# A transformer's first mixture of experts on eight cores: ScalarE's x times sigmoid in place of tanh and two passes, the f16 split on two other engines, gates by tanh

## The chip, the cores and the metric

The kernel runs on all 8 cores of one Trainium2 chip. Each core takes one of the 8 sequences of the input (512 tokens of 128 features) and does the whole model on it; the cores don't talk to each other. The metric is the device time of the slowest core in microseconds. A core has TensorE (PE, matrix products into PSUM; PEld is its weight load), VectorE (DVE), ScalarE (ACT), GpSimd (POOL, which can't reach PSUM) and SyncE (SP, which here only issues transfers). The five have queues of their own and meet through semaphores.

## The reference

Two layers, with x of 512 tokens x 128 features per core. No tokens are dropped and every expert is computed for every token.

```
layer 0: h  = x + attention(layernorm(x))        16 heads of 8, rope, causal window of 128
         x1 = h + (silu(f @ w1) * (f @ w3)) @ w2  f = layernorm(h), hidden 352
         mixture 1, on n = layernorm(x1), 8 experts of hidden 256:
           p = softmax(n @ router); the best two, weights renormalised
           x2 = x1 + sum_e cw[e] * (silu(n @ m1[e]) @ m2[e])
layer 1: the same shape with local and strided attention, then
         mixture 2: 8 experts of one matrix each and a bias, best two gated by softmax
```

With two experts kept, the renormalised weights depend on the difference of the two best logits alone: 1/(1+exp(d)) and exp(d)/(1+exp(d)) with d = second minus first.

## The kernel before

**One written order.** All instructions follow one text, ORDER, a list of 651 steps such as `moe_up(0,3)` or `split_m1(2)`. Each engine runs through this list and emits those steps that it has a function for (`run`); a step that two engines know (`exp(L,J,i)` is the scores on PE and the exponential on ACT) is emitted on both. So the place of a step in ORDER is its place in the queue of its engine, and nothing else is scheduled. `done(step)` gives the semaphore value that a step leaves. SP's queue holds only the loads at the start and the four stores at the end, ACT's queue four loads at the start.

**Stages.** Tokens are worked on in halves H of 256 or tiles J of 128. To about 57 us: first norm, projections, rope, attention of layer 0 (`max` takes each row's maximum of the scores from PSUM on DVE, `exp`, `pv`), the gated feed-forward (`ffn_up`, `ffn_tanh`, `ffn_silu`, `ffn_gate`, `ffn_down`) of half 0. Then the first mixture, half 0 and half 1, 16 units of one expert on one half; the second half's feed-forward lies among the units of half 0. From about 101 us the attention of layer 1, and behind it the second mixture (`expert`, `weighed`, `joined`, `gated`) tile by tile.

**One unit of the first mixture.** `moe_up` (PE, L662): six products into one PSUM bank, [128 hidden x 2 x 256 tokens], weights and features as f16 pairs of a high and a low part, weights scaled by 64. `moe_tanh` (ACT, L842): tanh of half the bank, f32, into SBUF. `moe_gate` (DVE, L1092): (tanh + 1) times the bank, again from PSUM, gives hs, which is 128 times silu. `hidden_high` (ACT, helper line L749): hs rounded to f16. `hidden_low` (POOL, L1239): hs minus its f16 part, f16. `moe_down` (PE, L678): twelve products. `moe_scale` (DVE, L1103): two instructions, acc plus the gate's weight times the result. Banks, hs and the f16 pair are double: `moe_up` of unit u waits for `moe_gate` of u-2, `moe_gate` of u for `hidden_low` of u-2, `hidden_high` of u for `moe_down` of u-2.

**Gates.** For each tile: `best` (the eight best logits), `which` (their indices), `chosen` (two rows of ones and zeros), `below` (d, L1050), `gate_exp` (ACT), `gate_sum` (L1066), `gate_recip` (L1070), `gate_mix` (L1076), `gates` (cw, L1083). The second mixture has the same steps with first index 1.

**POOL besides.** It splits the expert weights into f16 pairs, in quarters (`split_m1`, `split_m2`) and halves (`split_we`); one such step is three instructions of 128x512, L1222 to L1224. It also takes the powers for the norms (`rstd`, `rstd_tile`), one of four block builds of the keys (`blocks_pool`), and `base`, `bias_pair`, `x2`.

**ScalarE's table.** Exp, Tanh, Identity and Copy are the functions in use; the trace has one table load, at 2.67 us.

## Time and profile before

| what | value |
|---|---|
| median of 3 runs | 157.5 us (155.33 to 158.06) |
| the profiled execution | 156.91 us |
| its span, slowest core (core 2) | 155.0 us; the other cores 149.5 to 154.3 |
| mean granted TensorE clock, core 2 | 0.966 of 2.4 GHz |
| busy over the span | PE 133.6, DVE 116.2, ACT 85.9, POOL 82.9 us |
| from first to last unit (61.85 to 100.3 us) | 38.45 us for 16 units |

The profiled execution's own time is 1.9 us more than its span; this is what lies before the first and after the last instruction. The difference between the cores is mostly when their input arrives and where the clock falls. Busy time of PE is modelled and not PE at its peak. The rows on which the prediction rests are in a section of their own below.

### The profile page before, as it was taken

How to read it: one execution, taken by the hardware profiler on the slowest of the kernel's cores; microseconds unless marked ns; L12 is line 12 of the kernel's file. 1: busy time of each engine (PE TensorE's matmuls, PEld its weight loads, DVE VectorE, ACT ScalarE, POOL GpSimd, SP SyncE). 2: the span in 40 equal slices, each digit the busy share in tenths (PEclk: the TensorE clock that was granted, in tenths of full speed). 3: DMA queues.
4: the chain of work that ended last, by engine and by line, in shares of the span. 5: the costliest groups of instructions: out<-in, count | busy, mean ns of one | idle time of the engine just before them, and what ended most of it. 6: DMA issues, size and time to landing. Idle time of an engine off the chain costs nothing.

```text
span 155.0 us, 5591 instructions; the slowest of 8 cores (149.5 to 155.0 us)
## 1 busy us (share of the span) xinstructions
PE 133.6 (86%) x2300; PEld 90.9 (59%) x2300; DVE 116.2 (75%) x352; ACT 85.9 (55%) x195; POOL 82.9 (54%) x132
## 2 busy tenths in 40 slices
PE   4929988899999996799879969889999999999960
PEld 1216435465878794588667747635666687795310
DVE  3124888998686856899995898897979756478584
ACT  3010591799554633774645667974979465661420
POOL 1239099918999992599934946930041021531640
PEclk9995999999999999999977999999999999999995
DMA  5799940000000000000000000000000000000001
GB/s 133 187 203 352 357 147 0 0 6 4 8 4 4 0 4 0 4 0 0 4 2 0 0 4 0 0 4 0 6 6 4 0 4 4 4 0 21 0 17 34
DMA packets 2892, 5.93 MB, mean 38 GB/s; under 512 B 426, under 2 KB 1706, under 8 KB 2604
## 3 DMA queue, kind: packets, MB, share of 16 engines
q1 hardware_dynamic: 2164, 5.09, 10.9%
q10 hardware_dynamic: 704, 0.49, 1.3%
q8 instruction: 18, 0.29, 0.8%
q14 instruction: 6, 0.05, 0.1%
HBM read 5.32 MB, written 0.26 MB: 36 GB/s over the span
## 4 chain that ended last, share of the span: by engine, by line
PE 59%; DVE 12%; POOL 11%; ACT 6%; issue 5%; DMA 5%; ACTq 0%; DVEq 0%
PE banks L585 11%; POOL moe_hidden_pair L1239 7%; PE banks L523 7%; PE banks L561 6%; DMA xin<-x_dram 5%; PE banks L724 4%; PE banks L533 3%; DVE maxima L966 3%; PE banks L733 2%; PE banks L566 2%; PE banks L662 2%; DVE acc L1103 2%; PE banks L722 2%; DVE nrm L912 2%; PE banks L471 1%
## 5 line engine op out<-in xcount | busy, mean ns | idle before, releaser
L966 DVE TENSOR_REDUCE maxima<-banks 128x3 f32<-128x480 f32 (+1 forms) x48 | 27.3, 594 | 4.8 <-PE banks L533 3.4
L818 ACT ACTIVATE probs<-banks 128x512 f32<-128x512 f32 (+1 forms) x36 | 20.3, 584 | 12.1 <-PE banks L566 6.2
L1239 POOL TENSOR_TENSOR moe_hidden_pair<-moe_hidden,moe_hidden_pair 128x512 f16<-128x512 f32 x16 | 18.4, 1161 | 9.2 <-ACT moe_hidden_pair L749 9.1
L523 PE MATMUL banks<-k_blocks,k_q_rows 96*32 96x480 f16 (+2 forms) x256 | 19.1, 305 | 1.4 <-DVE maxima L966 1.4
L1215 POOL TENSOR_SCALAR k_blocks<-k_q_rows,in_small 96x256 f16<-96x256 f16 x16 | 7.7, 498 | 18.8 <-ACT k_q_rows L749 18.8
L1193 POOL TENSOR_SCALAR ve<-mv 128x2 f32<-128x2 f32 (+1 forms) x16 | 3.1, 197 | 26.5 <-DVE mv L1005 16.8
L585 PE MATMUL banks<-probs,v_blocks 128*32 128x128 f32 (+3 forms) x448 | 16.9, 238 | 0.0
L585 PE MATMUL banks<-probs,own_sum 128*32 128x128 f32 (+3 forms) x448 | 16.6, 234 | 0.2 <-issue 0.2
L749 ACT ACTIVATE k_q_rows<-banks 96x512 f16<-96x512 f32 (+1 forms) x20 | 11.3, 587 | 7.1 <-PE banks L543 4.9
L678 PE MATMUL banks<-m_pair,moe_hidden_pair 128*128 128x128 f16 x192 | 13.6, 224 | 1.1 <-POOL moe_hidden_pair L1239 0.6
L561 PE MATMUL banks<-k_q_rows,k_blocks 104*128 104x128 f16 (+3 forms) x224 | 14.0, 198 | 0.7 <-ACT k_q_rows L749 0.4
L749 ACT ACTIVATE moe_hidden_pair<-moe_hidden 128x512 f16<-128x512 f32 x16 | 10.1, 631 | 6.3 <-DVE moe_hidden L1092 3.7
L678 PEld LDWEIGHTS banks<-m_pair,moe_hidden_pair 128*128 128x128 f16 x192 | 11.8, 100 | 3.0 <-issue 2.3
L662 PE MATMUL banks<-ft_pair,m_pair 128*128 128x256 f16 x96 | 13.6, 289 | 0.0
L561 PEld LDWEIGHTS banks<-k_q_rows,k_blocks 104*128 104x128 f16 x224 | 11.8, 97 | 1.9 <-ACT probs L818 0.7
L1092 DVE SCALAR_TENSOR_TENSOR moe_hidden<-moe_tanh,banks 128x512 f32<-128x512 f32 x16 | 10.8, 677 | 2.1 <-ACT moe_tanh L842 1.6
L585 PEld LDWEIGHTS banks<-probs,own_sum 128*32 128x32 f32 x448 | 12.0, 110 | 0.4 <-issue 0.4
L585 PEld LDWEIGHTS banks<-probs,v_blocks 128*32 128x32 f32 x448 | 10.7, 109 | 2.5 <-issue 1.1
L793 ACT ACTIVATE k_blocks<-k_q_rows,in_small 96x256 f16<-96x256 f16 x28 | 11.6, 498 | 0.2 <-DVE k_q_rows L948 0.2
L842 ACT ACTIVATE moe_tanh<-banks 128x512 f32<-128x512 f32 x16 | 9.4, 596 | 4.1 <-PE banks L662 3.8
L983 DVE RECIPROCAL denominators<-banks 128x128 f32<-128x128 f32 x8 | 7.6, 954 | 4.7 <-PE banks L585 4.7
L1194 POOL TENSOR_TENSOR rs<-ve,minus_half 128x2 f32<-128x2 f32 (+1 forms) x16 | 10.1, 630 | 1.3
(168 smaller groups left out, 304.6 us busy)
## 6 DMA issues: line engine op xcount, KB each, us to landing
in_m<-w_m SPq DMA_DIRECT2D x2, 1024.0 KB, 13.9
in_dense<-w_dense SPq DMA_DIRECT2D x1, 612.0 KB, 11.4
in_we<-w_we SPq DMA_DIRECT2D x1, 512.0 KB, 16.2
in_second<-w_second SPq DMA_DIRECT2D x1, 328.0 KB, 15.8
in_front<-w_front SPq DMA_DIRECT2D x1, 322.0 KB, 5.9
in_masks<-w_masks SPq DMA_DIRECT2D x1, 264.0 KB, 10.6
in_rope<-w_rope SPq DMA_DIRECT2D x1, 256.0 KB, 7.7
in_rope<-w_rope ACTq DMA_DIRECT2D x1, 256.0 KB, 10.2
```

The source lines that it names most:

```text
L523: pe.matmul(b[KB * j:KB * (j + 1), WIN * n0:WIN * (n0 + n)].rearrange("p (a b c) -> p a b c", a=n, c=KB), kq[0:PAIR, hg, 1, KB * qb:KB * ( ...
L561: pe.matmul(b[:, col:col + q], kd[0:ROWS, hg, PADB + kb].rearrange("p h k -> p (h k)"), kq[0:ROWS, hg, 1, P * J + q0:P * J + q0 + q], star ...
L585: mm = pe.matmul(b[KB * hg:KB * (hg + 1), P * half + q0:P * half + q0 + q], w, probs[:, n_fill % 3, col:col + q], start=(i == 0 and at == ...
L662: mm = pe.matmul(pair(2 + u % 2)[:, m], m1p[:, a, at:at + P], fp3[:, b, tok(H)], start=(n == 0), stop=(n == 2))
L678: mm = pe.matmul(bank(u % 2)[:, P * j:P * (j + 1)], hp[:, u % 2, a, m, P * j:P * (j + 1)], m2p[:, b, 2 * e + m], start=(m == 0 and n == 0) ...
L749: return act.activation(o, i, ACT.Copy)
L793: ins = act.activation(kd[0:PAIR, g, PADB + NBH * H:PADB + NBH * (H + 1), h, :], kq[0:PAIR, g, 0, tok(H)].rearrange("p (b k) -> p b k", k=KB),
L818: act.activation(probs[:, n_fill % 3, 0:n], bank(2 + n_fill % 2)[:, 0:n], ACT.Exp, scale=SCALE).then_inc(s_exp, 1)
L966: dve.tensor_reduce(mx[:, J, PB * f:PB * f + n], bank(n_fill % 2)[:, 0:WIN * n].rearrange("p (a b) -> p a b", a=n), AX.X, ALU.max).then_in ...
L1092: dve.scalar_tensor_tensor(hs[:, u % 2], mth[:, u % 2], 1.0, pair(2 + u % 2), ALU.add, ALU.mult).then_inc(s_hs, 1)
L1194: return pool.tensor_tensor(r[:, tiles], ve[:, n, tiles], minus_half[:, 0:tiles.stop - tiles.start], ALU.pow)
L1239: pool.tensor_tensor(hp[:, u % 2, 1], hs[:, u % 2], hp[:, u % 2, 0], ALU.subtract).then_inc(s_hlo, 1)
```

## The change

It replaces the functions of a unit, computes the gates in another form, and writes a new ORDER of 613 steps.

- `moe_silu` (ACT) writes hs = silu(bank/64) from PSUM in one pass, with the function Silu, which the kernel before doesn't use. `moe_tanh` and `moe_gate` are gone. It waits for `hidden_low` of u-2; `moe_up` of u waits for `moe_silu` of u-2.
- `hidden_high` moves to POOL: f16 of 128*hs, one tensor_scalar of 128x512, f32 to f16. `hidden_low` moves to DVE: one scalar_tensor_tensor, 128*hs minus the f16 part, both inputs in SBUF.
- A gate is 0.5 +- 0.5*tanh(d/2), so that no sum and reciprocal are needed: `gate_mix` is now three small DVE instructions that don't wait for ACT, and `gates` one. In the first mixture `below2`, `chosen2` and `gate_tanh2` do two tiles at once. `ffn_tanh` stays a tanh.
- The first Exp on ACT is emitted ahead of ORDER, and `ffn_up(0,0)` and `ffn_up(0,1)` get a wait for the last two maxima.

```diff
-            def moe_tanh(H, e):
+            def moe_silu(H, e):
                 u = E * H + e
                 act.wait_ge(s_mup, u + 1)
-                act.activation(mth[:, u % 2], pair(2 + u % 2), ACT.Tanh, scale=0.5 / WSCALE).then_inc(s_mth, 1)
-            def hidden_high(H, e):
-                u = E * H + e
-                act.wait_ge(s_hs, u + 1)
                 if u >= 2:
-                    act.wait_ge(s_y, u - 1)
-                copy(hp[:, u % 2, 0], hs[:, u % 2]).then_inc(s_hhi, 1)
+                    act.wait_ge(s_hlo, u - 1)
+                act.activation(hs[:, u % 2], pair(2 + u % 2), ACT.Silu, scale=1.0 / WSCALE).then_inc(s_hs, 1)
+            def gate_tanh2(H):
+                act.wait_ge(s_ls0, done("below2", H))
+                act.activation(ge[:, 0, til(H)], lead[:, 0, til(H)], ACT.Tanh, scale=0.5).then_inc(s_le0, 1)
-            def gate_exp(k, j):
+            def gate_tanh(k, j):
                 act.wait_ge(s_ls, done("below", k, j))
-                act.activation(ge[:, k, j:j + 1], lead[:, k, j:j + 1], ACT.Exp).then_inc(s_le, 1)
+                act.activation(ge[:, k, j:j + 1], lead[:, k, j:j + 1], ACT.Tanh, scale=0.5).then_inc(s_le, 1)
...
-            def gate_sum(k, j):
-            def gate_recip(k, j):
             def gate_mix(k, j):
-                d.wait("chosen", k, j)
-                dve.wait_ge(s_le, done("gate_exp", k, j))
-                d.mark(dve.scalar_tensor_tensor(mix[:, k, j], hit[:, k, j, 1], ge[:, k, j:j + 1], hit[:, k, j, 0],
-                                                ALU.mult, ALU.add), "gate_mix", k, j)
+                if k:
+                    d.wait("chosen", k, j)
+                else:
+                    d.wait("chosen2", j // 2)
+                half = 0.5 / (2.0 * WSCALE * WSCALE, WSCALE)[k]
+                first, second = hit[:, k, j, 0], hit[:, k, j, 1]
+                d.mark(dve.tensor_scalar(mix[:, k, j], second, half, None, ALU.mult), "gate_second", k, j)
+                d.wait("gate_second", k, j)
+                dve.scalar_tensor_tensor(both[:, k, j], first, half, mix[:, k, j], ALU.mult, ALU.add)
+                d.mark(dve.scalar_tensor_tensor(apart[:, k, j], first, -half, mix[:, k, j], ALU.mult, ALU.add), "gate_mix", k, j)
             def gates(k, j):
-                d.wait("gate_recip", k, j)
                 d.wait("gate_mix", k, j)
-                dve.tensor_scalar(cw[k][:, j], mix[:, k, j], gsum[:, k, j:j + 1], (1.0 if k else 0.5 / WSCALE) / WSCALE,
-                                  ALU.mult, ALU.mult).then_inc(s_cw, 1)
+                dve.wait_ge(s_le if k else s_le0, done("gate_tanh", k, j) if k else done("gate_tanh2", j // 2))
+                dve.scalar_tensor_tensor(cw[k][:, j], apart[:, k, j], ge[:, k, j:j + 1], both[:, k, j],
+                                         ALU.mult, ALU.add).then_inc(s_cw, 1)
-            def moe_gate(H, e):
+            def below2(H):
+            def chosen2(H):
...
+            def hidden_low(H, e):
                 u = E * H + e
+                dve.wait_ge(s_hhi, u + 1)
+                dve.scalar_tensor_tensor(hp[:, u % 2, 1], hs[:, u % 2], HSCALE, hp[:, u % 2, 0],
+                                         ALU.mult, ALU.subtract).then_inc(s_hlo, 1)
...
-            def hidden_low(H, e):
+            def hidden_high(H, e):
                 u = E * H + e
-                pool.wait_ge(s_hhi, u + 1)
-                pool.tensor_tensor(hp[:, u % 2, 1], hs[:, u % 2], hp[:, u % 2, 0], ALU.subtract).then_inc(s_hlo, 1)
+                pool.wait_ge(s_hs, u + 1)
+                if u >= 2:
+                    pool.wait_ge(s_y, u - 1)
+                pool.tensor_scalar(hp[:, u % 2, 0], hs[:, u % 2], HSCALE, 1.0, ALU.mult, ALU.mult).then_inc(s_hhi, 1)
```

The new ORDER, told by queue, as far as the prediction speaks of it (- before, + after):

```
POOL to rstd(2,0):
- rstd(0,1) base(0) clear_v blocks_pool(0,0,3) split_m1(3) base(1) bias_pair blocks_pool(0,1,3) split_we(0)
-   rstd_tile(1,0) split_m2(3) split_m1(1) rstd_tile(1,1) split_m2(1) split_m2(0) split_m1(0) split_m2(2) rstd(2,0)
+ rstd(0,1) clear_v blocks_pool(0,0,3) base(0) base(1) bias_pair blocks_pool(0,1,3) split_m1(3) split_m1(0)
+   rstd_tile(1,0) split_m2(3) split_m2(1) rstd_tile(1,1) split_m2(0) split_m2(2) split_m1(1) split_we(0) rstd(2,0)
POOL behind it:
- rstd_tile(1,2) rstd_tile(1,3) hidden_low(0,0) split_m1(2) hidden_low(0,1) hidden_low(0,2) split_we(1) ... x2(0) ...
+ rstd_tile(1,2) split_m1(2) rstd_tile(1,3) hidden_high(0,0) ... (x2(0) and split_we(1) after blocks_pool(1,1,3))
ACT, attention, second half:
- blocks_act(0,1,1) blocks_act(0,1,2) rows_act(0,1,3)     + blocks_act(0,1,1) rows_act(0,1,3) blocks_act(0,1,2)
PE, start of the mixture:
- turn_half(2,0) turn_tile(1,2) route_logits(0) out(0,3) moe_up(0,0)
+ turn_half(2,0) route_logits(0) turn_tile(1,2) moe_up(0,0) out(0,3)
ACT from there: + moe_features(0) features_tile(0,2) moe_silu(0,0) gate_tanh2(0) features_tile(0,3) moe_silu(0,1)
+   ffn_tanh(1,0) ffn_tanh(1,1) moe_silu(0,2) ffn_tanh(1,2) moe_silu(0,3) ... moe_silu(1,7) ... max_rows(1,0) exp(1,0,0)
PE, end:
- turn_tile(4,2) logits(2) out(1,3) expert(1,0) expert(1,1) expert(2,0) turn_tile(4,3) logits(3) expert(2,1) expert(3,0) expert(3,1)
+ turn_tile(4,2) expert(1,0) out(1,3) logits(2) expert(1,1) expert(2,0) turn_tile(4,3) expert(2,1) logits(3) expert(3,0) expert(3,1)
DVE, end:
- best(1,3) ... gated(1,0) ... gated(1,1) ... gated(1,2) gates(1,3) gated(1,3) gated(3,0) gated(3,4) gated(3,1) ...
+ best(1,3) ... gates(1,3) gated(3,0) gated(3,4) gated(3,1) gated(3,5) gated(1,0) gated(3,2) gated(1,1) gated(3,3) ...
```

## Rows read from the trace of the kernel before

**Rows 1.** Busy time by stretch, core 2: start:end, length, then busy us of each engine.
```profile
61.85:112.00 50.15, 43.85 (x587) 32.33 (x588) 45.21 (x137) 33.96 (x76) 29.43 (x36) 0.97 0.01 2
112.00:140.00 28.00, 27.80 (x700) 20.79 (x691) 19.45 (x64) 18.02 (x42) 7.39 (x17) 1.00 0.02 4
35.36:56.80 21.44, 20.99 (x485) 16.48 (x489) 15.58 (x40) 12.32 (x25) 20.52 (x31) 1.00 0.01 4
```

**Rows 2.** The chain that ended last, by engine (section 4 of the page).
```profile
PE 59%; DVE 12%; POOL 11%; ACT 6%; issue 5%; DMA 5%; ACTq 0%; DVEq 0%
```

**Rows 3.** Groups by line, 54 to 102 us: count, busy us, mean ns, idle before.
```profile
L749 ACT ACTIVATE moe_hidden_pair<-moe_hidden 128x512 f16<-128x512 f32 x16 | 10.1, 631 | 6.3 <-DVE moe_hidden L1092 3.7 <-PE banks L678 2.3
L842 ACT ACTIVATE moe_tanh<-banks 128x512 f32<-128x512 f32 x16 | 9.4, 596 | 4.1 <-PE banks L662 3.8
L793 ACT ACTIVATE k_blocks<-k_q_rows,in_small 96x256 f16<-96x256 f16 x8 | 3.3, 495 | 0.0
...
L1092 DVE SCALAR_TENSOR_TENSOR moe_hidden<-moe_tanh,banks 128x512 f32<-128x512 f32 x16 | 10.8, 677 | 2.1 <-ACT moe_tanh L842 1.6 <-POOL moe_hidden_pair L1239 0.3
```

**Rows 4.** Groups by line and form of POOL, whole span.
```profile
L1239 POOL TENSOR_TENSOR moe_hidden_pair<-moe_hidden,moe_hidden_pair 128x512 f16<-128x512 f32 x16 | 18.4, 1161 | 9.2 <-ACT moe_hidden_pair L749 9.1
...
L1222 POOL TENSOR_SCALAR m_pair<-in_m 128x512 f16<-128x512 f32 x8 | 4.9, 616 | 0.0
```

**Rows 5.** Timeline, POOL and DVE around 67 us: start, duration, instruction.
```profile
67.18 1.15 POOL L1224 TENSOR_TENSOR m_pair<-in_m,m_pair 128x512 f16<-128x512 f32 x1
67.42 2.05 DVE L1083 TENSOR_SCALAR cw<-mix,gate_sum 128x8 f32<-128x8 f32 x2
68.29 2.27 POOL L1239 TENSOR_TENSOR moe_hidden_pair<-moe_hidden,moe_hidden_pair 128x512 f16<-128x512 f32 x2
```

**Rows 6.** Durations (min/median/max) of four DVE forms, whole span.
```profile
L1083 DVE TENSOR_SCALAR cw<-mix,gate_sum x8: 223/231/1201, 67.4 to 148.3; 128x8 f32<-128x8 f32 x8
...
L1076 DVE SCALAR_TENSOR_TENSOR mix<-hit,gate_exp x8: 216/227/859, 65.1 to 147.5; 128x8 f32<-128x8 f32 x8
...
L1050 DVE TENSOR_TENSOR lead<-top x8: 127/156/751, 62.8 to 146.6; 128x1 f32<-128x1 f32 x8
...
L912 DVE TENSOR_SCALAR nrm<-acc,mv,rs x4: 344/552/1162, 88.2 to 103.6; 128x128 f32<-128x128 f32 x4
```

**Rows 7.** Timeline, one DVE form with and without POOL at work.
```profile
16.11 0.43 DVE L936 TENSOR_TENSOR k_q_pairs<-k_q,k_q_pairs 128x256 f16<-128x256 f32 x1
...
28.19 1.19 POOL L1252 TENSOR_SCALAR in_be<-in_be 2x1024 f32<-2x1024 f32 x1
28.41 1.25 DVE L936 TENSOR_TENSOR k_q_pairs<-k_q,k_q_pairs 128x256 f16<-128x256 f32 x1
```

**Rows 8.** Busy time by stretch, core 2; PEclk (granted clock) is third from the end.
```profile
79.50:83.00 3.50, 3.50 (x25) 2.79 (x25) 2.27 (x12) 1.37 (x4) 2.37 (x2) 0.51 0.00 0
```

**Rows 9.** Timeline of ACT: table load, the first mixture's start, the second attention's.
```profile
2.67 1.28 ACT L754 ACT_TABLE_LOAD   x1 [2.67 <-issue]
3.96 0.20 ACT L754 ACTIVATE warmed<-minus_half 128x1 f32<-128x1 f32 x1
...
62.71 1.25 ACT L842 ACTIVATE moe_tanh<-banks 128x512 f32<-128x512 f32 x2 [1.23 <-PE banks L662]
...
108.73 0.60 ACT L818 ACTIVATE probs<-banks 128x512 f32<-128x512 f32 x1 [0.57 <-PE banks L566]
```

**Rows 10.** Timeline: POOL's second block build, DVE's norm(2,0), PE's turn_half(2,0).
```profile
35.36 1.83 POOL L1215 TENSOR_SCALAR k_blocks<-k_q_rows,in_small 96x256 f16<-96x256 f16 x4 [3.72 <-ACT k_q_rows L749]
...
57.94 0.60 DVE L912 TENSOR_SCALAR nrm<-x,mv,rs 128x128 f32<-128x128 f32 x2 [0.39 <-POOL rs L1194]
...
59.35 0.44 PE L440 MATMUL banks<-in_ident,nrm 128*128 128x128 f32 x2
```

**Rows 11.** Timeline of DVE at the end.
```profile
149.63 0.35 DVE L1155 TENSOR_SCALAR h<-banks,cw 128x128 f32<-128x128 f32 x1 [0.51 <-PE banks L724]
...
150.68 0.86 DVE L1159 SCALAR_TENSOR_TENSOR a<-banks,cw,a 128x128 f32<-128x128 f32 x3
```

More of the change, by code:

```diff
@@ L160 @@
-    gate_recip(1,3) weighed(2,6) gated(1,2) expert(3,1) joined(2,5) weighed(2,7) gates(1,3) gated(1,3) joined(2,6)
-    gated(3,0) joined(2,7) gated(3,4) gated(3,1) gated(3,5) gated(2,0) gated(3,2) gated(2,1) gated(3,3) gated(3,6)
-    gated(2,2) gated(3,7) gated(2,3) gated(3,8)
+    half_aggr(0,1) turn_half(0,0) rstd(0,1) features(0,0) clear_v project(0,0) rope_k(0) warm(2) rope(0,0) rope_q(0)
+    high_k(0) low_k(0) rope(0,1) high_q(0) low_q(0) norm(0,1) spread(0,0,0) spread(0,0,1) spread(0,0,2)
```

194 lines of the change are left out of this document (95 added, 99 removed).

## The prediction

> **What bounds the kernel now.** I read four views in this order. Busy time by stretch [rows 1] comes first. From 112 to 140 us, in the second attention, PE is busy 27.80 of 28.00 us; the change leaves that stage's products as they are, so nothing is to be won there. From 61.85 to 112 us, the mixture and the start of the second attention, PE is busy 43.85 of 50.15 us, but DVE 45.21, the fullest of the four; DVE's idle time is 4.94 us, ACT's 16.2. The chain that ended last [rows 2] has 59% on PE, but 29% on DVE, POOL and ACT together: their steps are links between the products. Then the lines [rows 3, 4]: a unit goes from PE through tanh 0.60, gate 0.68, high half 0.63 and low half 1.16 us, 3.07 us between its two products. Last the timeline, for what DVE's busy time is made of. Two instructions on eight elements a partition start at 67.42 us and last 2.05 us together, until POOL's running instructions end [rows 5]; alone they take 0.23 each [rows 6]. So DVE is short of time in this stretch, and part of its busy time is waiting for POOL.
>
> **The rows on that wait.** The longest against the median or the shortest of the same form [rows 6]: the pair of cw 2.05 - 0.46 = 1.6 us, mix 0.859 - 0.227 = 0.63, lead 0.751 - 0.156 = 0.60, nrm 1.162 - 0.344 = 0.82; in sum 3.65 us in the stretch. The closest kin of the new `hidden_low`, an f32 and an f16 input from SBUF and an f16 output, takes 0.43 us with POOL at rest and 1.25 us when it starts 0.22 us into an instruction of POOL [rows 7]. The Trainium skill says the same in "GPSIMD Engine Reference" (Key points): POOL shares its SBUF interfaces with VectorE and contends with DVE instructions that have two SBUF inputs or run in a 2-port mode. By that rule, on which the trace agrees, the change puts 16 new instructions in harm's way.
>
> **The change part by part**, against the profiled execution (156.91 us, 0.6 under the median of 157.5).
>
> 1. *DVE's work per unit.* `moe_gate` goes, 16 x 0.677; it read PSUM and never waited for POOL. `hidden_low` comes, not in the trace: 0.68 us, as `moe_gate` has the same 512 elements. Work 0. Its wait: lower bound 0 (0.43 at rest [rows 7]), upper bound a whole `hidden_high`, 0.62 us [rows 4], so 0 to 9.9 us for 16. POOL in the stretch goes from 29.43 [rows 1] by -18.6 (low halves) + 9.9 (high halves, 16 x 0.62) - 4.8 (two splits of 0.62 + 0.62 + 1.16 moved out) to 15.9 us, a third of the time. A chance meeting costs a third of 0.31 = 0.10 us; half as much again, because the next high half may be ready just as the low half starts: 0.15 x 16 = **+2.4**.
> 2. *Old stalls.* The same small instructions remain open to them, but POOL is half as busy and its instructions half as long: a quarter stays, **-2.7** of 3.65.
> 3. *Gates.* Per tile of the first mixture, one small tensor_scalar and three scalar_tensor_tensor at about 0.22 replace sum, reciprocal, mix and cw at 0.15 to 0.23 each; two tiles at once save about 0.15 a tile. **0**.
> 4. *The chain.* Silu 0.60 (the ACTIVATE of the same tile [rows 3]), high half 0.62, low half 0.68: 1.90 in place of 3.07 us. DVE's idle time is waits on such chains; I let it shrink by the same share, 4.94 x (1 - 1.90/3.07) = **-1.9**. ACT gives up 10.1 us of copies, but had 16.2 us idle there: nothing by itself. New waits of `moe_silu` on `hidden_low` of u-2 hold `ffn_tanh` and `features` in ACT's queue; ACT's idle time covers them.
> 5. *The clock.* From 79.5 to 83 us core 2 was granted 0.51 [rows 8], that is 1.2 GHz, behind gaps of PE while it waited for the norm; 1.7 us of PE's time went there. Denser feeding may save half: **-0.85**. Bounds -1.7 and 0.
> 6. *Table loads.* Silu is new. A load takes 1.28 us and the ACTIVATE starts 0.01 us behind it [rows 9]. If one table holds Silu and Tanh there are two: at `moe_silu(0,0)` and at `exp(1,0,0)`. ACT stood idle 1.23 us ahead of the first (if the load needn't wait for the products it hides, +0.05; PE gets `moe_up(0,0)` ahead of `out(0,3)`, which covers a little more) and 0.57 ahead of the second: **+0.75**. Bounds 0 and 2.6.
>    The Trainium skill, "ScalarE: Activation LUTs" (What ACT_TABLE_LOAD costs), has about 1.28 us for the load and 1.38 more for a drain, 2.66 in all; the trace shows the first part only, at a moment with nothing to drain. By the Trainium skill this item would be up to 2.8 us larger, 158.4 in all.
> 7. *POOL's queue before the mixture.* From 35.36 to 56.80 POOL is busy 20.52 of 21.44 us [rows 1], and `rstd(2,0)` stands behind it. `base(0)` leaves an idle moment and pushes `split_m1(3)`, 2.4 us, into this stretch. Against it, `rows_act(0,1,3)` is moved past `blocks_act(0,1,2)`, four times 0.41 us in step (0.495 each, overlapping, 3.3 for eight [rows 3]), so the block build that waited 3.72 us for ACT [rows 10] starts 1.65 earlier. Left 0.75 us late; the norm is ready at 57.94 + 0.60 = 58.54 and PE turns it at 59.35 [rows 10], slack 0.81: **0**. What is late next is `hidden_high(0,0)`, behind `split_m1(2)`.
> 8. *The end.* `logits(3)` comes one `expert` later, but PE has been given `expert(1,0)` ahead of `out(1,3)` and is there earlier by as much. Four `gated` of tile 1 move behind `gates(1,3)`; each occupies DVE 0.26 us (0.86 for three [rows 11]), +1.04, of which the 0.51 us that DVE waited for PE [rows 11] covers half: **+0.5**. Shorter gates are inside that.
> 9. The other reorderings of both attentions, no `exp`, `max` or `pv` more or less: 0, give or take 1. No transfer is moved past another; SP's queue is untouched.
>
> Sum: 2.4 - 2.7 - 1.9 - 0.85 + 0.75 + 0.5 = **-1.8**, to 155.1 us in the profiled execution's terms, 155.7 from the median. I take **155.6 us**.
>
> **The rivals.**
> - *The chain was the bound and the port stays free* (0.25). `hidden_low` follows its own `hidden_high`, so POOL has often just finished. No waits (-2.4), no old stalls (-0.9), second load hidden (-0.7): 155.6 - 4.0 = 151.6. For it: POOL waited 9.1 us for ACT's high halves [rows 4]. Against: DVE is full without any wait of its own making.
> - *The port makes it slower* (0.10). One place: `hidden_low` on DVE. When PE and ACT run ahead, POOL starts the high half of u+1 the moment it ends that of u, and each low half waits all of it: 9.9 in place of 2.4, 155.6 + 7.5 = 163.1. It decides from about 0.45 us of wait each upward (1.8 + 2% of the time over 16, on top of 0.15). Against it: `hidden_high` also waits for `moe_down` of u-2, which is late when DVE is. (The rule of the Trainium skill on the shared interfaces, "GPSIMD Engine Reference", Key points, is this rival's mechanism.)
> - *The queue before the mixture gives it back* (0.15). The block build isn't earlier, `rstd(2,0)` is 2.4 late less 0.81 of slack: +1.6, 157.2, no change.
> - *Silu and Tanh don't share a table* (0.05), so the change doesn't do what it says in one pass. Ten loads in place of two, +10.2 us of ACT; half inside its 16.2 idle: 160.7. The one load before served Exp, Tanh, Identity and Copy, which speaks for broad tables.
> - Forecast 0.42, with a range of its own of 153.6 to 157.6; something else 0.03.
>
> **How the numbers follow.** Two per cent, about what a measurement can tell here, is 3.1 us: under 154.4 is faster, over 160.6 slower. Faster: the first rival 0.25 and a tail of the forecast 0.05, 0.30. Slower: the port 0.09, tables 0.03, 0.12. The rest 0.58. The range 151.0 to 159.4 takes in the forecast, the queue rival and most of the first (0.80 in all); it leaves out the port and most of the tables. A clock that falls elsewhere, or inputs that arrive late, move any of these by 1 us.
>
> **What the profile after would show.** Right: two more table loads of 1.28 us, ahead of `moe_silu(0,0)` and `exp(1,0,0)`; `hidden_low` at 0.68 where POOL is idle and longer where it works, median under 0.85; POOL busy about 16 us from the first unit to 112; DVE still the fullest there; cw near 0.23; `rstd(2,0)` within 1 us of 57. Wrong if `hidden_low` is mostly above 1.1 us, if there are ten loads, if PE at 1.2 GHz fills more of the mixture than before, or if DVE's idle time in the stretch stays at 5 us, since then it wasn't the unit's chain that it waited for.

## The result, and the profile after

The changed kernel took **165.64 us** (median of four executions, 164.82 to 166.9) against 157.42 (155.33 to 158.06) for the kernel before on the same chip: ratio **1.062**, 95% interval 1.047 to 1.077. It is slower, above the predicted range of 151.0 to 159.4 us, and in a direction to which 0.12 was given. Some executions of every kernel here run with one half of the chip at a lower clock; the ratios leave them out, and since a few of the profiles below are such ones, stages are read by the least of the eight cores as well as by their median.

The page of the profiled execution (164.82 us) first: span, busy time of each engine, the granted clock in 40 slices, the chain that ended last.

```profile
span 163.0 us, 5567 instructions; the slowest of 8 cores (157.8 to 163.0 us)
PE 136.5 (84%) x2300; PEld 92.2 (57%) x2300; DVE 116.2 (71%) x348; ACT 79.4 (49%) x179; POOL 74.7 (46%) x132
...
PEclk9978999999999999999959999999965999999996
...
PE 59%; DVE 16%; POOL 8%; ACT 6%; issue 5%; DMA 4%; POOLq 0%; ACTq 0%; DVEq 0%
```

ACT and POOL are 6.5 and 8.2 us less busy than before, and the end is 8 us later: taking that work away did not shorten the kernel. The chain has 4 points more on DVE than [rows 2]. The third row shows a clock that falls over two slices at three quarters of the span; before it stayed up there.

**Where the time went.** Both traces, cut at the same instructions, in us; first the median of the eight cores' stage lengths, then the least of the eight (a core whose clock stayed up; in the third line after, the clock fell on all eight cores, and the least has the shortest fall, 3.4 us).

| stage | before | after |
|---|---|---|
| first transpose to first moe_up | 51.22, 49.98 | 52.14, 52.10 |
| mixture: first moe_up to last moe_scale | 38.26, 37.88 | 40.05, 38.61 |
| to the first exp of tile 2 (second attention, first part) | 25.06, 25.06 | 30.91, 29.72 |
| to the last expert product | 23.09, 22.92 | 22.57, 22.57 |
| from there to the last gated (tail) | 3.17, 3.17 | 4.64, 4.63 |
| first transpose to last gated | 142.00, 139.91 | 150.93, 147.99 |

Six of the nine microseconds lie in the third line. The changed kernel's timeline of DVE and POOL there (core 1: start, duration, instruction, idle time before and who ended it):

```profile
112.83 0.86 DVE L954 TENSOR_SCALAR k_blocks<-k_q_rows,in_small 96x256 f16<-96x256 f16 x4
115.14 0.42 DVE L1123 TENSOR_REDUCE gred<-banks 128x64 f32<-128x256 f32 x1 [1.45 <-PE banks L687]
...
115.68 0.30 DVE L962 TENSOR_REDUCE maxima<-banks 128x1 f32<-128x160 f32 x1
116.02 2.25 DVE L969 TENSOR_SCALAR maxima_pairs<-maxima 128x16 f16<-128x16 f32 x1
118.18 0.64 DVE L962 TENSOR_REDUCE maxima<-banks 128x3 f32<-128x480 f32 x1
118.75 0.68 DVE L974 SCALAR_TENSOR_TENSOR maxima_pairs<-maxima,maxima_pairs 128x16 f16<-128x16 f32 x1
...
115.03 1.83 POOL L1219 TENSOR_SCALAR k_blocks<-k_q_rows,in_small 96x256 f16<-96x256 f16 x4 [10.31 <-ACT k_q_rows L750]
116.83 1.40 POOL L1271 TENSOR_TENSOR x2b<-acc,in_second 128x256 f32<-128x256 f32 x2
118.21 0.61 POOL L1226 TENSOR_SCALAR we_pair<-in_we 128x512 f16<-128x512 f32 x1
118.80 0.61 POOL L1227 TENSOR_SCALAR in_we<-in_we 128x512 f32<-128x512 f32 x1
...
119.49 0.38 PE L539 MATMUL banks<-in_identh,maxima_pairs 128*8 128x128 f16 x2 [2.76 <-DVE maxima_pairs L974]
```

Read from the top: the new order puts `g_peak` ahead of `max(1,1,5)` on DVE, and `g_peak` waits 1.45 us for `g_scores`. That brings `max_high(1,1)` to 116.02, when POOL has been in its block builds for 1 us and has, behind them without a gap, `x2(1)`, `x2(0)` and `split_we(1)` to come, the last two moved here by the change. An instruction on 16 elements a partition, 0.17 us before, lasts 2.25 us and ends as the second sum ends; the next of its kind takes 0.68. It is so on all eight cores (2.24 to 2.25 us). PE, which needs both for the maxima's transposes, stands 2.76 us. Busy time of the stretches behind (columns as in [rows 1]):

```profile
62.46:112.00 49.54, 42.40 (x503) 31.31 (x503) 40.69 (x131) 25.61 (x56) 16.90 (x30) 0.97 0.01 2
112.00:119.40 7.40, 4.61 (x139) 3.51 (x138) 5.92 (x14) 4.90 (x13) 4.37 (x8) 0.98 0.01 2
119.40:126.00 6.60, 6.51 (x92) 3.79 (x96) 4.67 (x10) 3.58 (x8) 1.16 (x2) 0.50 0.02 4
```

From 119.4 to 126 us the granted clock is 0.50, that is 1.2 GHz, with PE full: 6.6 us for 3.3 us of work. Gap 2.76 and clock 3.3 make the 6 us on this core. The gap is 2.75 to 2.77 us on every core; the clock fell on all eight, between 1.3 us before its end and 1.9 us behind it, for 3.4 to 13.7 us, and this is why the stage takes from 29.72 to 33.25 us. In [rows 1] the same work, 112 to 140 us, ran with PE 27.80 of 28.00 us busy at 1.00.

The first of these rows is the mixture and the start of the second attention, to be held against the first of [rows 1]: DVE is busy 40.69 of 49.54 us where it was busy 45.21 of 50.15, but PE only 42.40 where it had 43.85. DVE got 4.5 us of relief, and its idle time rose from 4.94 to 8.85 us. By what ended it: 2.1 us for PE's `moe_down` (1.0 before), 1.9 for POOL's half of a unit (0.3), 1.5 for the norms' powers on POOL (0.6), while the 1.6 us for `moe_tanh` fell away. The unit's three instructions by line (count, busy us, mean ns, idle before and what ended it; DVE's from 62.46 to 112 us, the other two over the span):

```profile
L1095 DVE SCALAR_TENSOR_TENSOR moe_hidden_pair<-moe_hidden,moe_hidden_pair 128x512 f16<-128x512 f32 x16 | 10.8, 688 | 2.0 <-POOL moe_hidden_pair L1246 1.9
...
L1246 POOL TENSOR_SCALAR moe_hidden_pair<-moe_hidden 128x512 f16<-128x512 f32 x16 | 9.9, 619 | 21.7 <-PE banks L676 20.5
...
L841 ACT ACTIVATE moe_hidden<-banks 128x512 f32<-128x512 f32 x16 | 9.6, 598 | 12.6 <-DVE moe_hidden_pair L1095 6.5
```

Every engine of the unit waits for another one of it: POOL 20.5 us for `moe_down` two units back, ACT 6.5 us for `hidden_low` two units back, DVE 1.9 for POOL.

The two extra table loads stand where they were expected:

```profile
62.93 1.28 ACT L841 ACT_TABLE_LOAD   x1
64.23 0.60 ACT L841 ACTIVATE moe_hidden<-banks 128x512 f32<-128x512 f32 x1
...
109.63 1.28 ACT L814 ACT_TABLE_LOAD   x1
...
110.93 0.60 ACT L814 ACTIVATE probs<-banks 128x512 f32<-128x512 f32 x1
```

### The profile page after: what moved, and what is told of

It reads as the page before. It is cut to its first block, busy times and chain, and to the rows that moved or that the text cites. A ratio compares the mean times of both kernels' runs of the same rounds, so it can differ in the third digit from the quotient of the medians.

```text
span 163.0 us, 5567 instructions; the slowest of 8 cores (157.8 to 163.0 us)
## 1 busy us (share of the span) xinstructions
PE 136.5 (84%) x2300; PEld 92.2 (57%) x2300; DVE 116.2 (71%) x348; ACT 79.4 (49%) x179; POOL 74.7 (46%) x132
## 4 chain that ended last, share of the span: by engine, by line
PE 59%; DVE 16%; POOL 8%; ACT 6%; issue 5%; DMA 4%; POOLq 0%; ACTq 0%; DVEq 0%
PE banks L581 11%; PE banks L557 6%; PE banks L519 5%; PE banks L676 5%; DMA xin<-x_dram 4%; DVE maxima L962 3%; PE banks L529 3%; PE banks L660 3%; PE banks L722 3%; POOL k_blocks L1219 2%; PE banks L623 2%; PE banks L562 2%; ACT k_q_rows L750 2%; POOL rs L1198 2%; DVE nrm L908 2%
## 5 line engine op out<-in xcount | busy, mean ns | idle before, releaser
L519 PE MATMUL banks<-k_blocks,k_q_rows 96*32 96x480 f16 (+2 forms) x256 | 20.2, 320 | 3.4 <-DVE maxima L962 1.9
L1246 POOL TENSOR_SCALAR moe_hidden_pair<-moe_hidden 128x512 f16<-128x512 f32 x16 | 9.9, 619 | 21.7 <-PE banks L676 20.5
L581 PE MATMUL banks<-probs,v_blocks 128*32 128x128 f32 (+3 forms) x448 | 17.5, 241 | 0.0
L841 ACT ACTIVATE moe_hidden<-banks 128x512 f32<-128x512 f32 x16 | 9.6, 598 | 12.6 <-DVE moe_hidden_pair L1095 6.5
L557 PE MATMUL banks<-k_q_rows,k_blocks 104*128 104x128 f16 (+3 forms) x224 | 14.7, 204 | 0.8 <-ACT probs L814 0.5
L1095 DVE SCALAR_TENSOR_TENSOR moe_hidden_pair<-moe_hidden,moe_hidden_pair 128x512 f16<-128x512 f32 x16 | 10.8, 688 | 2.0 <-POOL moe_hidden_pair L1246 1.9
L519 PEld LDWEIGHTS banks<-k_blocks,k_q_rows 96*32 96x32 f16 x256 | 6.9, 96 | 9.2 <-issue 6.2
```

Of the source, the lines that this page charges most:

```text
L519: pe.matmul(b[KB * j:KB * (j + 1), WIN * n0:WIN * (n0 + n)].rearrange("p (a b c) -> p a b c", a=n, c=KB), kq[0:PAIR, hg, 1, KB * qb:KB * ( ...
L557: pe.matmul(b[:, col:col + q], kd[0:ROWS, hg, PADB + kb].rearrange("p h k -> p (h k)"), kq[0:ROWS, hg, 1, P * J + q0:P * J + q0 + q], star ...
L581: mm = pe.matmul(b[KB * hg:KB * (hg + 1), P * half + q0:P * half + q0 + q], w, probs[:, n_fill % 3, col:col + q], start=(i == 0 and at == ...
L1095: dve.scalar_tensor_tensor(hp[:, u % 2, 1], hs[:, u % 2], HSCALE, hp[:, u % 2, 0], ALU.mult, ALU.subtract).then_inc(s_hlo, 1)
```

## The experiments

In all of them a short diff is against the kernel named in the sentence before it; stage lengths are read from the traces as in the table above.

### Order or unit: four runs on one chip

**e1: the new functions in the old order.**

```
-ORDER = the changed kernel's
+ORDER = the old one, with moe_tanh -> moe_silu; moe_gate, gate_sum, gate_recip taken out
```

> The changed kernel's functions (Silu, high halves on GpSimd, low halves on VectorE, gates by tanh) in the order of the kernel before: every step keeps its old place, the two single steps of a pair of tiles take the place of the second. Theory ORDER (the time was lost by the reordering, above all in the second attention, 110 to 125 us): 156.5 to 160, that is the old time with 1.3 to 2.6 us for two table loads and something back for the shorter chain. Rival UNIT (the new division of a unit's work and the loads cost it): 163 to 166, as the changed kernel.

Measured 164.14 us, ratio 1.030 (1.006 to 1.055). Theory ORDER expected 156.5 to 160 and fell; the rival named the size right. But the place differs from the changed kernel's: from the last moe_scale to the end it is as before (25.21 to the first exp of tile 2, 3.17 in the tail), and the loss is in the mixture, 44.60 us on the least core (37.88 before). The first moe_up comes at 49.94 us on the least core, as before (49.98; 52.10 in the changed kernel). With the new unit the old order doesn't fit the mixture, and it fits the rest better than the new one.

**e2: the changed kernel with the old second half.**

```
 ... blocks_act(1,0,2)            # up to here the changed kernel's order
+half_stats(3,1) ...              # from here on the old one
+hidden_high(0,3) split_we(1)     # and these two into the mixture, as before
+hidden_high(1,3) x2(0)
```

> The changed kernel with the old order from half_stats(3,1) on (the second attention and the tail), x2(0) and split_we(1) back at their old places in the mixture; all before that as in the changed kernel. By the marks of the two traces the stage from there on took 7.3 us more (8.9 of 8.9 at the end against 1.6 at the last moe_scale). Theory ORDER: 158.5 to 160.5. Rival UNIT: 164 or more.

Measured 162.74 us, ratio 1.027 (1.011 to 1.043), between the two. The first part of the second attention is back at 25.55 us (from 29.72), the tail at 3.17 (from 4.63): that the second half's order cost this is shown. The mixture got longer, 42.82 us in place of 38.61. Its timeline (core 1) shows why:

```profile
72.06 0.62 POOL L1246 TENSOR_SCALAR moe_hidden_pair<-moe_hidden 128x512 f16<-128x512 f32 x1 [2.36 <-PE banks L676]
72.64 0.62 POOL L1226 TENSOR_SCALAR we_pair<-in_we 128x512 f16<-128x512 f32 x1
73.22 1.05 POOL L1227 TENSOR_SCALAR in_we<-in_we 128x512 f32<-128x512 f32 x1
74.35 1.16 POOL L1228 TENSOR_TENSOR we_pair<-in_we,we_pair 128x512 f16<-128x512 f32 x1
75.48 1.20 POOL L1246 TENSOR_SCALAR moe_hidden_pair<-moe_hidden 128x512 f16<-128x512 f32 x2
...
76.13 1.08 DVE L1095 SCALAR_TENSOR_TENSOR moe_hidden_pair<-moe_hidden,moe_hidden_pair 128x512 f16<-128x512 f32 x1 [1.82 <-POOL moe_hidden_pair L1246]
```

`split_we(1)` stands for 2.8 us between two high halves that are now links of each unit. DVE waits 1.82 us for the next one, and then `hidden_low` itself takes 1.08 us (0.68 at rest) beside a high half on POOL. This one place is some 2 of the 4.2 us; e5 takes the split and the sum away together.

**e3: GpSimd's followers moved out of the way.**

```
+rstd(3,1) x2(0) x2(1) split_we(1)     # were behind blocks_pool(1,1,3)
```

> The changed kernel with x2(0), x2(1) and split_we(1) moved, on GpSimd, from behind blocks_pool(1,1,3) to behind rstd(3,1), where GpSimd stands idle for 10.3 us; nothing else. Theory PORT (max_high(1,1), 2.25 us, and max_split(1,1), 0.68, wait on VectorE while GpSimd runs four block builds, two sums and a split without a gap; PE then stands 2.76 us and its clock falls): max_high waits only for the block builds, so 1 to 1.5 us back, max_split 0.5, and 0.5 to 1 of clock: 162.5 to 164. Rival QUEUE (the loss is the wait for g_scores, 1.45 us, that g_peak puts ahead of max(1,1,5), and the changed order of PE): 165 to 166.

Measured 161.42 us, ratio 1.015 (1.001 to 1.028): by the medians of two measurements 4.2 us under the changed kernel. Theory PORT (162.5 to 164) holds and was sized too small. `max_high(1,1)` takes 0.43 us and `max_split(1,1)` 0.16 (core 1):

```profile
111.74 0.42 DVE L1123 TENSOR_REDUCE gred<-banks 128x64 f32<-128x256 f32 x1 [1.45 <-PE banks L687]
...
112.62 0.43 DVE L969 TENSOR_SCALAR maxima_pairs<-maxima 128x16 f16<-128x16 f32 x1
...
111.63 1.84 POOL L1219 TENSOR_SCALAR k_blocks<-k_q_rows,in_small 96x256 f16<-96x256 f16 x4 [7.35 <-ACT k_q_rows L750]
```

The first part of the second attention is 26.83 us on the least core (29.72), although `g_peak` still waits its 1.45 us. It would be 0.8 less, but the sums now stand beside `norm(3,1)`, a fault that e10 shows.

**e4: the global keys' steps at their old places.**

```
-g_keys blocks_dve(1,1,0) rows_act(1,1,3) g_peak max(1,1,5) ... g_scores ... max_high(1,1)
+blocks_dve(1,1,0) rows_act(1,1,3) max(1,1,5) ... max_high(1,1) g_keys ... max(1,2,1) g_scores g_peak
```

> The changed kernel with the three steps of the global keys at their old places: g_keys behind max_high(1,1), g_scores behind max(1,2,1) on PE, g_peak behind that. VectorE then reaches max(1,1,5), max_high(1,1) and max_split(1,1) before GpSimd starts blocks_pool(1,1,3) and its followers. Theory PORT and theory QUEUE both expect the PE gap of 2.76 us gone: 161 to 162.5. If neither is right (the loss is elsewhere in the order of PE): 165 to 166.

Measured 160.25 us (ten executions), ratio 1.021 (1.013 to 1.028): 5.4 us under the changed kernel, and a little under the 161 to 162.5 expected. The intervals of e3 and e4 overlap, so neither can be called the faster. DVE and POOL on core 1:

```profile
114.27 0.17 DVE L969 TENSOR_SCALAR maxima_pairs<-maxima 128x16 f16<-128x16 f32 x1
...
115.32 0.17 DVE L974 SCALAR_TENSOR_TENSOR maxima_pairs<-maxima,maxima_pairs 128x16 f16<-128x16 f32 x1
...
115.38 1.83 POOL L1219 TENSOR_SCALAR k_blocks<-k_q_rows,in_small 96x256 f16<-96x256 f16 x4 [10.31 <-ACT k_q_rows L750]
117.18 1.41 POOL L1271 TENSOR_TENSOR x2b<-acc,in_second 128x256 f32<-128x256 f32 x2
```

POOL does the same 5.6 us of work in a row; DVE passed a moment earlier, so nothing waits, and on no core does the clock fall between 95 and 140 us: 25.65 us to the first exp of tile 2. Each of e3 and e4 takes away one of the two conditions, lateness on DVE and a long row on POOL, and either gives most of the loss back (on the least core 2.9 and 4.1 of the 4.7 us). That settles the second attention.

### The mixture: four runs on the next chip

**e5: the mended order**, from e2:

```
-hidden_high(0,3) split_we(1) ... hidden_high(1,3) x2(0)
+rstd(3,1) x2(0) split_we(1)
```

> As the run with the old second half, but x2(0) and split_we(1) go, on GpSimd, behind rstd(3,1) and not into the mixture. Theory QUEUE OF GPSIMD (in that run the four microseconds of split_we(1) stood between two high halves, which are now links of the unit's chain: the last moe_scale came 3.45 us later than in the changed kernel): those 3.45 us come back, less some 0.5 that split and sum take from the second attention's start: end 144.5 to 145.5 us behind the first transpose by the median core, against 147.45; 159 to 160.5. Rival ORDER OF PE (the old second half simply fits worse behind the new first half): no gain, 162 to 163.

Measured 160.89 us, ratio 1.031 (1.019 to 1.043). The end lies at 145.30 us behind the first transpose by the median core, as expected (the time is 0.4 us over the expected 159 to 160.5); the mixture is back at 38.61 us, and 0.7 us is paid in the stage behind it (6.77 from the last moe_scale to the second tile's first maximum, 6.06 in e2). So far everything by stages adds up, and the kernel is still 3.3 us over the one before by the median core.

**e6: no table loads.**

```
-act.activation(hs[:, u % 2], pair(2 + u % 2), ACT.Silu, scale=1.0 / WSCALE)
+act.activation(hs[:, u % 2], pair(2 + u % 2), ACT.Tanh, scale=1.0 / WSCALE)
```

> As the mended order, with Tanh in place of Silu in the sixteen units: the values of the mixture are wrong, the shapes, engines and waits the same, and both extra table loads of 1.28 us fall away. Theory LOADS ON THE PATH: the first delays moe_silu(0,0), for whose products PE was ready 1 us earlier, the second exp(1,0,0): 1 to 2 us under the mended order. Rival HIDDEN: the mixture has slack behind its first unit, within 0.3 us of the mended order.

Measured 160.35 us, ratio 1.022 (1.014 to 1.030). By stage, least core against e5: mixture 38.62 against 38.61, second tile's first maximum to first exp of tile 2 19.35 against 19.50. The first load costs nothing, the second 0.15 us: HIDDEN. (The medians of e5 and e6 differ by 0.5 us, but their intervals overlap.)

**e7: four buffers** for `moe_hidden` and `moe_hidden_pair`.

```
-hs ... [P, 2, 2, TH];  act.wait_ge(s_hlo, u - 1);  pool.wait_ge(s_y, u - 1)
+hs ... [P, 4, 2, TH];  act.wait_ge(s_hlo, u - 3);  pool.wait_ge(s_y, u - 3)
```

> As the mended order, with four buffers instead of two for moe_hidden and moe_hidden_pair: moe_silu(u) then waits for hidden_low(u-4), hidden_high(u) for moe_down(u-4). Theory RING (with two buffers ScalarE, GpSimd and PE wait for one another in a ring: GpSimd stood 20.5 us for moe_down of u-2, ScalarE 6.5 for hidden_low of u-2): 1.5 to 3 us under the mended order, the stretch from the first moe_down to the last moe_scale 28.5 to 30 us in place of 31.6. Rival ORDER (PE's and VectorE's written order is what the units wait in, these waits are only where the lateness shows): within 0.5 us of the mended order.

Measured 161.13 us, ratio 1.029 (1.019 to 1.039): no faster. The mixture is 37.43 us on the least core, 1.2 less than with two buffers, under what RING expected, and the median core gives half of it back in the next stage (26.91 in place of 26.29 us), where the clock fell on four of eight cores.

**e8: the new functions in the old order, split and sum out of the mixture**, from e1:

```
-ffn_gate(1,2) split_we(1) ... hidden_high(1,3) x2(0)
+rstd(3,1) x2(0) split_we(1)
```

> The new functions in the old order, as in the first run, but x2(0) and split_we(1), on GpSimd, behind rstd(3,1). Theory QUEUE OF GPSIMD: in the old order too the split stands ahead of a high half; 3 to 3.5 of the 5.9 us come back that the mixture lost against the kernel before: 160 to 161. Rival: the mixture in the old order loses by the place of the low halves on VectorE; then under 1 us comes back, 163.

Five executions, 162.88 to 171.41 us; no ratio. By the trace the mixture takes 43.14 us on the least core against 44.60 in e1, and 43.46 against 46.19 by the median. So 1.5 us came back, or 2.7 by the median, between the rival's 1 and the 3 to 3.5 of the theory: most of what doesn't fit in the old order is neither the split nor the sum. e5 has the same functions and both at the same places, and its mixture takes 38.61, so the other 4.5 us are the order of the steps. In e1 ACT stood 20.4 us for `hidden_low` of an earlier unit (6.5 in the changed kernel), which points at its place on DVE; moving it alone was not tried.

### What paces the mixture: four runs

**e9: the first attention in the old order too**, from e5:

```
+clear_keys begin ... turn_half(2,0) recip(0,3)     # the old order up to here
 moe_features(0) ...                                # the mended one from here
```

> As the mended order, but the first attention too in the old order: everything ahead of moe_features(0) stands as in the kernel before, the mixture as in the changed kernel, the rest as in the mended order. Theory SUM OF STAGES (each stage's length is its own): moe_low(0) at 50.1 us behind the first transpose by the median core in place of 52.2, the mixture 40 us as in the changed kernel, the second half 52.8: end 143 to 144, time 158 to 160, still 1 to 2 over the kernel before. Rival: the mixture's units wait for GpSimd's splits, which the old order puts elsewhere, and the 1.5 us are lost again: end 145.

Measured 162.98 us, ratio 1.044 (1.017 to 1.071). The mixture is 38.67 us on the least core, as in e5, so the rival's 1.5 us weren't lost again; but on six of eight cores the clock fell between 28 and 43 us, and the end lies at 146.93 us in place of 143 to 144. Whether the first attention's gain adds up can't be told from it. e15 takes it up again.

**e10: high halves on ScalarE**, from e7 (four buffers).

```
-# @block.gpsimd
-pool.tensor_scalar(hp[:, u % 4, 0], hs[:, u % 4], HSCALE, 1.0, ALU.mult, ALU.mult)
+# @block.scalar, same place in the order
+act.activation(hp[:, u % 4, 0], hs[:, u % 4], ACT.Copy, scale=HSCALE)
```

> As the run with four buffers, but ScalarE writes the high half, straight behind its Silu, and GpSimd has no part in a unit. Theory HANDOFF (the new unit goes through four engines, and GpSimd's other work, norms and splits, stands in the chain): a unit's chain loses one passage between engines; the stretch from the first moe_up to the last moe_scale, 39 us there, falls to 37 to 38. Rival VECTORE (VectorE's written order and its 85% load set the pace of the mixture): 39 us again, within 0.5.

Measured 159.77 us, ratio 1.022 (1.003 to 1.040). The mixture takes 36.82 us on all cores, 0.6 under e7's least, 2.3 under its median and 1.1 under the kernel before: HANDOFF. But from 95 to 112 us four of eight cores lose what it won. First core 1, whose clock stayed up, then core 7, whose clock fell (columns as in [rows 1]):

```profile
98.55 1.32 DVE L916 TENSOR_SCALAR nrm<-acc,mv,rs 128x128 f32<-128x128 f32 x2 [0.34 <-POOL rs L1206]
...
98.49 0.72 POOL L1271 TENSOR_TENSOR x2b<-acc,in_second 128x256 f32<-128x256 f32 x1
99.18 0.61 POOL L1234 TENSOR_SCALAR we_pair<-in_we 128x512 f16<-128x512 f32 x1
...
100.02 0.41 PE L436 MATMUL banks<-in_ident,nrm 128*128 128x128 f32 x2 [0.79 <-DVE nrm L916]
```

```profile
98.00:101.00 3.00, 2.18 (x20) 0.81 (x20) 2.65 (x5) 1.46 (x6) 2.92 (x5) 0.79 0.00 0
101.00:104.00 3.00, 3.00 (x14) 1.42 (x10) 1.35 (x5) 0.30 (x2) 0.72 (x1) 0.50 0.00 0
104.00:108.00 4.00, 4.00 (x40) 1.89 (x42) 2.51 (x4) 3.34 (x6) 0.00 (x0) 0.50 0.02 6
```

The mend had its own fault: the sum behind `rstd(3,1)` runs just when DVE norms with the result of `rstd(3,1)`, and the pair of instructions takes 1.32 us. PE stands 0.79 to 0.82 us for it on every core.

**e11 and e12: half of a low half, half of a high half** (from the third unit on; mended order, two buffers).

```
-hidden_low:  hp[:, u % 2, 1], hs[:, u % 2], HSCALE, hp[:, u % 2, 0]
+hidden_low:  the same with [..., 0:128] of 256 tokens          # e11
+hidden_high: the same with [..., 0:128] of 256 tokens          # e12
```

> As the mended order, but from the third unit on hidden_low works on half of its elements (the other half of the low values is stale): 14 times some 0.30 us less of VectorE and of the chain. Theory VECTORE (its time sets the mixture's pace): last moe_scale 3 to 4 us earlier than the 92.45 of the mended order. Theory CHAIN (the sum of a unit's steps sets it): 1.5 to 4, and the next run shows the same. Rival FIXED (neither; the norms' chain and PE's order set it): under 1.

> As the mended order, but from the third unit on hidden_high works on half of its elements (the other half is stale): 14 times some 0.25 us less of GpSimd and of the chain, nothing less of VectorE. Theory CHAIN: last moe_scale as much earlier as in the run with half of the low halves, 1.5 to 3.5 us. Theory VECTORE: under 1 us here and 3 to 4 there. Rival FIXED: under 1 in both.

Mixture on the least core: 37.33 us (e11) and 37.10 (e12), against 38.61: 1.3 and 1.5 less (two executions with a median of 160.79 us, and one of 160.64; no ratio). Taking time from POOL, which is a third busy, helps as much as taking it from DVE: CHAIN for both in kind, VECTORE refuted. But a low half took 0.42 in place of 0.68 us and a high half 0.40 in place of 0.62, 3.6 and 3.1 us for 14 units, of which 35 and 49% arrived; so the chain paces some of the units and not all.

### One part at a time, and the best version found

**e13: e10 with the sum and the split moved once more.**

```
+rstd(3,0) x2(0) ... x2(1) split_we(1)
```

> As the run with the high halves on ScalarE, but on GpSimd x2(0) goes back to its old place behind rstd(3,0), and split_we(1) behind x2(1) in the second attention, where PE has a queue of products. Theory NORM (behind rstd(3,1) the sum x2(0) made the second half of norm(3,1) wait, 1.32 us for the pair of instructions against 0.60; PE stood 0.79 us for it, and on four of eight cores its clock then fell for 3 to 5 us of time): first to second tile's maxima 5.0 to 5.3 us in place of 6.06 on every core, no clock under 0.9 in the slices from 95 to 115; end 140 to 141.5 behind the first transpose, 155 to 157: level with or a little under the kernel before. Rival FIT (the clock falls there because the new mixture ends with less work for PE): the clock still falls on some cores, 158 to 160.

Measured 157.06 us (twelve executions), ratio 0.995 (0.989 to 1.001). DVE's norm on core 1:

```profile
98.51 0.60 DVE L916 TENSOR_SCALAR nrm<-acc,mv,rs 128x128 f32<-128x128 f32 x2 [0.33 <-POOL rs L1206]
```

From the first tile's to the second tile's first maximum it takes 5.34 us (5.00 before, 6.06 in the mended order); no core has a clock under 0.9 between 95 and 115 us; the end is at 141.41 us by the median core. Theory NORM. The mixture, which has its sum back, takes 37.21 us, 0.4 more than in e10.

**e14: Silu alone.** ScalarE writes Silu and the high halves, GpSimd the low ones, in the old order:

```
-dve.scalar_tensor_tensor(hs, mth, 1.0, pair(2 + u % 2), ALU.add, ALU.mult)      # moe_gate
-act.activation(mth[:, u % 2], pair(2 + u % 2), ACT.Tanh, scale=0.5 / WSCALE)
+act.activation(hs[:, u % 4], pair(2 + u % 2), ACT.Silu, scale=1.0 / WSCALE)
```

> One part alone, in the old order: ScalarE writes x times its sigmoid by Silu and, as before, the high halves; the low halves stay on GpSimd; moe_gate falls away; gates by tanh, two tiles at once; four buffers for moe_hidden, which takes the place of the two of moe_tanh and two of moe_hidden. The low halves are kept unscaled, as before. Theory CHAIN (a unit's steps in series set the pace): they fall from 3.07 to 2.39 us, 16 units at about 1.8 us each lose 2 to 4 us, less the first table load: first moe_up to last moe_scale 36.5 to 38.5 in place of 39.45, time 154.5 to 157. Rival SLACK (the old order was fitted to the old chain, and the waits go elsewhere): 39 to 40, 157 to 158.5. Rival GPSIMD (its low halves at 1.16 us and its splits are the pace): 39 to 41.

Five executions, 158.12 to 160.77 us, on a chip where the kernel before had 156.64 to 167.71: no ratio. The mixture is 37.28 us on the least core (37.88 before) and 38.55 by the median (38.26): of the 2 to 4 us of theory CHAIN at most 0.6 arrived, nearer to SLACK. The rest is within 0.2 us of before. Dropping `moe_gate` in this order is worth 0.6 us on the least core, and by the median nothing.

**e15 and e17: e13 with the first attention in the old order**, the edit of e9 made on e13.

> As the run with the high halves on ScalarE and GpSimd's sum and split cleared, but with the first attention in the old order, everything ahead of moe_features(0). On cores whose clock stays up the first moe_up then comes at 50.4 us behind the first transpose and not at 52.1. Theory SUM OF STAGES: 1 to 1.8 us less, 154.5 to 156. Rival CLOCK (in the old order of the first attention the clock falls on more cores between 27 and 40 us, and the slowest of eight sets the time, as in the run where this was first tried): 157 to 160.

> The same kernel as the run before last, in five rounds against the kernel before, since four executions a side gave 155.9 against 157.4 and no interval. Theory SUM OF STAGES (on cores whose clock stays up it ends at 138.5 to 139.3 us behind the first transpose, the kernel before at 139.9 to 142.2): 1 to 1.5% faster, ratio 0.985 to 0.992. Rival CLOCK (the slowest core's clock takes it back): 0.995 to 1.01.

e15: 155.91 us (154.71 to 157.3) against 157.37 (155.08 to 158.13) on the same chip. e17, the same kernel measured again: ratio **0.986**, interval 0.972 to 0.9995, from two executions a side (155.64 and 155.91 us against 157.12 and 157.96). The first moe_up comes at 49.27 us on the least core (52.13 in e13), 51.82 by the median, since the clock still falls on some. So this version is level with the kernel before or up to 1.4% faster; an interval that just leaves out 1, from so few executions, doesn't settle which. Against the changed kernel it is some 7% faster (0.986 over 1.062, two measurements).

**e16: the changed kernel with only `hidden_high` on ScalarE.**

> The changed kernel with one function moved: hidden_high on ScalarE in place of GpSimd, same order, two buffers. Theory TWO LOSSES (second attention 6 us by its order, mixture about 2 by the passage through GpSimd): first moe_up to last moe_scale 37.5 to 38.5 us in place of 40.2, the second attention as bad as before, 163 to 164.5. Rival: ScalarE, whose queue now holds the high halves behind other work, gives nothing: 165 to 166.

Measured 163.55 us, ratio 1.040 (1.023 to 1.056). The mixture is 37.11 us on the least core (38.61), 37.12 by the median (40.05); the second attention is as bad as ever (29.81), `max_high(1,1)` again 2.25 us. TWO LOSSES: the mixture's went away and the second attention's stayed.

## Why the prediction was wrong

**Step 9, the reorderings, failed, and with it the forecast.** "No transfer is moved past another" was true, and so was that in 112 to 140 us "nothing is to be won". But steps were moved past one another on POOL and DVE, and a stage in which PE is 99% busy has much to lose. The prediction had the row of the mechanism, [rows 7], and put the cost of `x2(0)`, `x2(1)`, `split_we(1)` and `g_peak` under "0, give or take 1". In that stage it measured 4.7 us on the least core and 5.9 by the median, of which the second table load is some 0.15. The error was to price a moved step by its own length and its queue, and not by what DVE meets while POOL runs it. e3 and e4 show both conditions. The new order of the first attention, in the same step, cost up to 2.1 us more (item 7).

**The reading of the mixture, "so DVE is short of time in this stretch", failed too.** The prediction said itself what would refute it: DVE's idle time staying at 5 us. It went to 8.85, and DVE, busy 40.69 us, is no longer the fullest there (PE 42.40). Item by item:

1. *hidden_low's waits, +2.4:* 0. Duration 0.69 us in the mean (0.75 the longest), as at rest: it starts when its own high half has ended, and POOL waits for PE then. The second rival was right on the mechanism and wrong on the place: waits of DVE for POOL made the kernel slower, in `max_high(1,1)` and `max_split(1,1)`. The rule of the Trainium skill ("GPSIMD Engine Reference", Key points) cited there names DVE instructions with two SBUF inputs; the trace agrees for `max_split(1,1)`, which has two, 0.68 us for 0.17. `max_high(1,1)`, 2.25 for 0.17, has one, and whether it runs in a 2-port mode no run here shows.
2. *Old stalls, -2.7:* they shrank nearly as said. In core 1's mixture the first two cw take 0.22 us each and the next two 0.35 together; left are lead once at 0.59 and two norm pairs at 0.99 and 0.95. The rows had missed some: before, the norm pairs at 76.35 and 88.18 us took 1.42 and 1.84, and 0.60 is the time of a pair alone. The time won went into waits.
3. *Gates, 0:* nothing measured against it; in the tail they are in item 8.
4. *The chain, -1.9:* from the start of the activation to the end of the low half a unit took 4.88 us before and 3.52 after (medians over 128 units), 1.36 less where 1.17 was said; the waits between its instructions stayed at 1.7 us in the mean. What failed is the step from chain to stage: a shorter unit did not make 16 units shorter. In place of 1.9 us won, the mixture lost 0.7 on the least core and 1.8 by the median. On the least core the ring of two buffers costs 1.2 us (e7) and the passage through POOL 1.5 (e16), both together 1.8 (e10); without the passage the mixture is 0.8 us shorter than before (e16), so the passage is more than the whole loss there.
5. *The clock, -0.85:* a loss. In the mixture the clock fell to 1.2 GHz on six of eight cores, on four before; the prediction had named that as a sign of being wrong. A mixture with such a stretch takes 40.0 to 40.3 us in place of 38.6, which is most of what the median core lost there.
6. *Table loads, +0.75:* both came, at the places said, and cost 0.0 and 0.15 us (e6, on the mended order). The Trainium skill's "ScalarE: Activation LUTs" has 1.28 us and a drain of 1.38; the trace agrees on the first, and shows ACTIVATE 0.01 to 0.02 us behind each load with no gap of the drain's size ahead of it.
7. *POOL's queue before the mixture, 0:* the first moe_up came 0.9 us later by the median and 2.1 on the least core. With the old order of the first attention it is back at 49.94 (e1), and at 49.27 in e15. It wasn't this queue: `rstd(2,0)` came 1.9 us later (48.42 us behind the first transpose on core 7, 46.51 before), but ahead of it POOL stood idle 0.27 to 0.30 us on all eight cores, waiting for DVE's aggregate (the two lines below the list). The rival that named the queue was near in size (+1.6) and wrong on the mechanism, so its size was luck. The loss lies further up in the first attention and belongs to step 9; what it is made of was not traced.
8. *The end, +0.5:* the tail took 1.46 us more and the stage ahead of it 0.35 to 0.5 less, 1.0 in all. The bound of 1.04 without any cover was nearer than the cover that was assumed.

POOL ahead of `rstd(2,0)`, the changed kernel, core 7:

```profile
54.75 1.16 POOL L1228 TENSOR_TENSOR we_pair<-in_we,we_pair 128x512 f16<-128x512 f32 x1
56.21 0.19 POOL L1197 TENSOR_SCALAR ve<-mv 128x2 f32<-128x2 f32 x1 [0.30 <-DVE mv L904]
```

By stages, on the median core: ahead of the mixture +0.9 us (0 was said), the mixture +1.8 (-3.0 was said, in items 1, 2, 4, 5 and the first load), the first part of the second attention +5.9 (+0.7 was said, the second load), from there to the end +0.9 (+0.5 was said). The medians don't add up exactly; the whole is +8.9 where -1.8 was said.

**What stays open.** What the up to 2 us in the new order of the first attention are made of; what paces those units of the mixture that gave nothing back when a link got shorter (e11, e12); why `max_high(1,1)` sat through two block builds and two sums in the changed kernel, but took only 0.43 us among block builds alone in e3; and why the clock falls on some cores and not others with the same trace ahead of it.

## What to carry to other kernels

When steps change places, list for each one that runs on POOL which short instructions of DVE will now stand beside it, and who waits for those; here two sums of 0.7 us and a split, met by a late DVE, cost five to six. A stage where one engine is 99% busy is the most fragile one, not a safe one: a gap of 2.8 us there cost 1.7 us or more again in clock. DVE, busy for 90% of the mixture, was not its bound; before a saving on it is counted, halve one link on an engine that is *not* busy: if the stage shrinks as well, it is the chain.
